# Moving the first sequence's back stage two steps, its picks three, z two and the turned weights four ahead, with one small scaling on ScalarE instead of VectorE

## Chip, cores and metric

One Trainium2 chip (trn2), the same program on its 8 cores, each with two of the sixteen sequences. The metric is the device time in microseconds (us) of the slowest core. Engines are called by name; in the profile TensorE is PE (weight loads PEld), VectorE DVE, ScalarE ACT, GpSimd POOL, SyncE SP.

## The reference, cut to what matters

```python
x = img_patches                                    # 16 x 256 x 256 float32
mod = (silu(c) @ wmod).reshape(16, 6, 1, 256)      # sa, ca, ga, sb, cb, gb; |ga|, |gb| kept at 0.25 or more
h = layernorm(x) * (1 + ca) + sa
x = x + ga * attention_part(h)
h = layernorm(x) * (1 + cb) + sb
x = x + gb * ffn_part(h)

def attention_part(x):
    h = gelu(x @ w_in.T + b_in)
    r = mamba(h, forward) + flip(mamba(flip(h), backward)) + h
    return (layernorm(r) * ln_g + ln_b) @ w_out.T + b_out

def mamba(x):                                      # inner width 512, 16 states, T = 256
    xi, z = split(x @ in_w.T)
    xi = silu(causal_conv_of_4_taps(xi))
    dtr, B, C = split(xi @ xproj.T)                # 128, 16, 16
    dt = softplus(dtr @ dt_w.T + dt_b)
    # for every channel d and state s: h[t] = exp(dt[t] * A[d,s]) * h[t-1] + dt[t] * xi[t] * B[t,s]
    y = sum_s(h[t] * C[t, s]) + xi * D
    return (y * silu(z)) @ out_w.T

def ffn_part(x):                                   # 8 experts, 64 atoms, 2048 entries, top 2
    logits = clip(x @ gate_w.T, -50, 50)
    rw, top = softmax of the two largest logits of each token
    weighted = (softmax(expert_atom_weights) @ atoms) * sigmoid(importance)      # 8 x 2048
    vals = sum_k(rw[:, k] * weighted[top[:, k]])                                 # tokens x 2048
    contrib = segment_sum(x[:, mask_idx % 256] * vals, mask_idx // 256)
    return x @ W.T + contrib
```

## The kernel before, in words

**Units and steps.** A core has two sequences, each with a forward and a backward scan: four units. A unit has 16 steps, one for each group of four states (`SQ`) of one block of 128 channels, so there are 64 steps s = 0 to 63. In step s:

- ScalarE writes the four decays exp(dt A) of 128x256 each into one of two PSUM buffers `decay_ps` (`decays`, L767; L765 zeroes the first column). They wait until the scan, or its product, two steps back has left the buffer.
- GpSimd writes u B into one of eight state buffers `h` (`times_b`, L559), which waits for `sum_done` of eight steps back.
- VectorE scans the 1024 elements (L1374). The result is multiplied by C, in even steps by VectorE (L1387), in odd steps by GpSimd (L571), there three steps late, behind its product with B of the step.
- TensorE sums the four states into `y_ps` with a unit matrix (`sum_states`, L1064; in a unit's first four steps with D xi, L1061), four steps late.

**What is hung onto the steps.** Each engine's program is one list in order. Tables say in which step an engine does a piece of other work: `PE_AT`, `ACT_AT`, `DVE_AT`, `POOL_AT` for the next unit's front (projections, conv, silu, softplus, z), counted from the step at which the unit before begins; `EXPERT_AT` in steps s for the weights of the experts; `BACK_AT` for the first sequence's back stage, counted from step 32. Within a step TensorE does first the front, then `entry_weights`, then `back`, and the sum of four steps back last. ScalarE does the step's decays first, then the front, the expert pieces and `back`. VectorE does scan and product, then `gate_y` (y times silu(z), L1405, in a unit's steps 3 and 5 for the unit before), conv (L1361), the expert pieces and `back`. An instruction that waits holds everything behind it on its engine.

**The work banks.** All of TensorE's other results go through two PSUM banks, `work_ps`. `bank_uses()` writes down the order of all uses from the tables; use i takes bank i % 2, and TensorE may start it (`bank_free`) when use i - 2 has been read by ScalarE or VectorE. Where the tables move, this order moves with them.

**Front pieces that are named later.** TensorE's projections for dt (L1043) and z (`inner`, L990); ScalarE's reading of them, `step_sizes` (softplus, L738, between two table loads, L890 and L653, in a unit's step 6) and `take_z` (L710); `silu_z` (L715, table load L866 for the last unit, in step `LAST_SILU` = 49).

**Expert weights.** `softmax_parts` on ScalarE in step 16 (L639: exponential of the 8x64 atom weights with its sum), `expert_scale` on VectorE in step 18 (L1531 reciprocal of the sum, L1532 scaling, L1533 reciprocal of a 128x128 tile), TensorE turns the 8x64 tile in step 24, VectorE copies it (L1632), TensorE mixes the atoms in step 25 (L1194), VectorE in step 27 weighs the entries and cuts them into three bf16 parts (`weigh_entries`: L1539, casts L1463, subtractions L1465, casts L1546), TensorE turns the result in four groups of four (step 41, L1203), and ScalarE copies each group (step 43, L648).

**Back stage of the first sequence.** join (TensorE, two tiles of tokens: L1078 and L1081), stats (VectorE), factors (GpSimd), norm (ScalarE, L774), turn, affine, attention output, residual (VectorE, L1411 and L1414) and statistics, second norm (`factors2`, `norm2`, `turn2`, `affine2`), a cut of the result into three bf16 parts (`cut`, `rest`, L803 and L1488), logits, `choose` on VectorE (L1419 to L1438), gates (`gap`, `weigh_gates`, L1444 to L1457), eight picks (TensorE, twelve matmuls each, L1124, copied by ScalarE two steps later, L833), turned gates, and in steps 64 to 67 values (L1141) and products (L1475). The second sequence's back stage follows after the loop, with the first one's last products between.

**DMAs.** SP loads B and C for each quarter of a unit (L463, L467) once the steps that used the buffer are through.

Of the kernel before, what the change touches and what calls it, by code (L numbers as in the profile page):

```python
# [27 lines left out]
ALU = mybir.AluOpType  # L28
ACT = mybir.ActivationFunctionType
# [34 lines left out]
SA, CA, GA, SB_, CB_, GB = range(6)  # L64


PE_AT = dict(turn_x=-12, w_in=-9, x0=-5, x1=-5, dtr=1, bc=2, dt0=3, dt1=4, z0=8, z1=9)
ACT_AT = dict(norm_x=-13, modulate=-10, gelu=-8, x0=-3, x1=-2, silu=1, dtr=3, bc=4, dt=6, z0=10, z1=11)
DVE_AT = dict(stats_x=-15, conv0=-1, conv1=-1)
POOL_AT = dict(factors_x=-12, inputs=12)  # L70

GATE_AT = (3, 5)

EXPERT_AT = dict(max=14, exp=16, scale=18, turn=24, copy=24, mix=25, weigh=27, turn_w=41, copy_w=43)

BACK_AT = dict(join=10, stats=11, factors=13, norm=13, turn=14, affine=15, attention=14, residual=16,
               factors2=18, norm2=18, turn2=18, affine2=20, cut=20, rest=20, cut2=21, rest2=21, logits=19,
               gates=20, gap=23, gates2=24, pick=22, copy_pick=24, turn_gate=30, copy_gate=32, value=32,
               product=32)
BACK_END = UNITS * STEPS + 16  # L80

# [80 lines left out]
def build(nc, x, smalls, w_in, in_w, xproj, dt_w, out_w, w_out, w_ffn, b_out, eaw, atoms, imp, idx, idx_row,  # L162
# [6 lines left out]
    with ExitStack() as ctx:  # L169
# [42 lines left out]
        eaw_sb = sb("eaw_sb", [E, A])  # L212
        eaw_s = sb("eaw_s", [E, 4])
# [27 lines left out]
        dt = [sb(f"dt{d}", [P, JB, T]) for d in (FWD, BWD)]  # L241
# [81 lines left out]
        soft_act = sem("soft_act")  # L323
# [310 lines left out]
        def _(act):  # L634
            def softmax_parts():

                act.wait_ge(experts_loaded, 16 * 3)
                act.wait_ge(soft_dve, 1)
                act.activation(eaw_sb[:], eaw_sb[:], ACT.Exp, bias=eaw_s[:, 0:1],  # L639
                               accum_out=eaw_s[:, 1:2]).then_inc(soft_act, 1)  # L640
                act.activation(imp_sb[:], imp_sb[:], ACT.Exp, scale=-1.0).then_inc(soft_act, 1)
                act.wait_ge(soft_act, 2)
                act.activation(imp_sb[:], imp_sb[:], ACT.Identity, bias=ones_col[:]).then_inc(soft_act, 1)

            def copy_weights():
                for i in range(NCH // 4):
                    made(act, f"turn_w{i}", 0)
                    act.activation(weighted_t[:, 4 * i:4 * i + 4, :],  # L648
                                   bank(f"turn_w{i}", 0).rearrange("p (c s) -> p c s", s=P), ACT.Copy)\
                        .then_inc(bank_read_act, 1)  # L650
# [272 lines left out]
            for s in range(STEPS * UNITS):  # L923
                decays(s // STEPS, s % STEPS)
                front(s)
                if s == EXPERT_AT["exp"]:
                    softmax_parts()
                if s == EXPERT_AT["copy_w"]:
                    copy_weights()
                back(s)  # L930
# [24 lines left out]
        def _(pe):  # L955
# [228 lines left out]
            def entry_weights(s):  # L1184
                if s == EXPERT_AT["turn"]:
                    bank_free(pe, "turn_e", 0)

                    pe.wait_ge(soft_dve, 2)
                    pe.transpose(bank("turn_e", 0)[0:A, 0:E], eaw_sb[:], ident[0:E, 0:E]).then_inc(bank_made, 1)
                if s == EXPERT_AT["mix"]:  # L1190
                    bank_free(pe, "mix", 0)
# [119 lines left out]
        def _(dve):  # L1311
            chained = [0]

            def chain(ins):

                chained[0] += 1
                ins.then_inc(dve_chain, 1)
                dve.wait_ge(dve_chain, chained[0])
# [209 lines left out]
            def expert_scale():  # L1528

                dve.wait_ge(soft_act, 3)  # L1530
                chain(dve.reciprocal(eaw_s[:, 2:3], eaw_s[:, 1:2]))  # L1531
                dve.tensor_scalar(eaw_sb[:], eaw_sb[:], eaw_s[:, 2:3], None, ALU.mult).then_inc(soft_dve, 1)  # L1532
                chain(dve.reciprocal(imp_sb[:], imp_sb[:]))  # L1533

            def weigh_entries():
# [186 lines left out]
```

## Time and profile before

| | us |
|---|---|
| median of 3 runs | 386.42 |
| lowest and highest | 385.55, 389.49 |
| the profiled execution's own time | 384.56 |
| its span (core 6, the slowest) | 382.8 |
| spans of the eight cores | 377.9 to 382.8 |
| busy: TensorE / VectorE / GpSimd / ScalarE | 303.2 / 300.0 / 262.7 / 217.0 |

The span is from the first to the last instruction; the execution's own time is 1.8 us more. Times of rows are counted from the span's start. A row of a timeline gives start, length (of several merged instructions: from the first start to the last end), engine, line, operation, output and inputs, form and count; in brackets the idle time before it and what ended it.

### The profile page before, as it was taken

Reading aid. Unit: us, or ns where it says so; the run is one execution under the profiler, and the core shown is the slowest. Engines: PE = TensorE matmul, PEld = TensorE weight load, DVE = VectorE, ACT = ScalarE, POOL = GpSimd, SP = SyncE. Lnnn points to the kernel's source line nnn. Section 1 sums busy time; section 2 is a strip of 40 time slices with the busy share of each in tenths; the row PEclk is TensorE's granted clock in tenths of the full one; section 3 lists DMA queues with packets and bytes.
Section 4 is the critical chain, followed back from the end, with each engine's and each line's share of the span. In section 5 each row is a group of like instructions: output and inputs, shape, how many; then the busy total and the mean of one; then the engine's idle time right before and its main releaser. Section 6 shows DMA issues by size and latency. Waiting matters only on the chain.

```text
span 382.8 us, 4398 instructions; the slowest of 8 cores (377.9 to 382.8 us)
## 1 busy us (share of the span) xinstructions
PE 303.2 (79%) x1479; PEld 244.8 (64%) x1479; DVE 300.0 (78%) x371; ACT 217.0 (57%) x477; POOL 262.7 (69%) x158
## 2 busy tenths in 40 slices
PE   2889561999758495999879598949199799989895
PEld 2766431888545383987668486738087688867684
DVE  2896769476899989479998819999999997834573
ACT  4366786787475295446777825955151742634471
POOL 5101974399999699279999959999655961920153
PEclk9999985899889697589999699966679899999999
DMA  7935008803213123003203312131203000000000
GB/s 188 298 116 162 8 0 200 193 11 103 74 37 110 33 76 100 15 0 110 110 11 101 115 55 68 41 110 37 76 0 98 1 0 2 1 2 1 11 31 29
DMA packets 9953, 26.17 MB, mean 68 GB/s; under 512 B 1157, under 2 KB 3592, under 8 KB 9738
## 3 DMA queue, kind: packets, MB, share of 16 engines
q1 hardware_dynamic: 9926, 25.88, 22.4%
q8 instruction: 12, 0.20, 0.2%
q14 instruction: 11, 0.09, 0.1%
q10 hardware_dynamic: 4, 0.00, 0.0%
HBM read 25.22 MB, written 0.66 MB: 68 GB/s over the span
## 4 chain that ended last, share of the span: by engine, by line
PE 32%; DVE 30%; ACT 13%; POOL 11%; issue 10%; DMA 2%; SPq 0%; DVEq 0%; POOLq 0%; ACTq 0%
PE y_ps L1064 9%; DVE decay_ps L1374 8%; POOL h L559 8%; DVE h L1374 6%; ACT decay_ps L767 5%; PE work_ps L1078 4%; PE work_ps L990 3%; DVE h L1387 3%; PE decay_ps L1162 3%; DVE xi L1361 3%; PE work_ps L1124 2%; POOL h L571 2%; PE work_ps L1194 2%; DMA h<-wmod_dram 2%; PE y_ps L1218 1%
## 5 line engine op out<-in xcount | busy, mean ns | idle before, releaser
L559 POOL TENSOR_TENSOR h<-u,bc_all 128x1024 f32<-128x1024 f32 x63 | 147.7, 2363 | 49.3 <-DVE bc_all L1612 26.1
L1064 PE MATMUL y_ps<-h,ident 128*128 128x256 f32 x512 | 132.5, 412 | 2.6 <-POOL h L571 2.6
L767 ACT ACTIVATE decay_ps<-dt,neg_a 128x255 f32<-128x255 f32 x256 | 105.9, 460 | 33.3 <-DVE h L1374 33.1
L1064 PEld LDWEIGHTS y_ps<-h,ident 128*128 128x128 f32 x512 | 105.9, 211 | 20.7 <-POOL h L571 3.0
L571 POOL TENSOR_TENSOR h<-h,bc_all 128x1024 f32<-128x1024 f32 x32 | 76.0, 2375 | 18.7 <-DVE h L1374 18.7
L1374 DVE TENSOR_TENSOR_SCAN h<-decay_ps,h 128x1024 f32<-128x1024 f32 x32 | 73.0, 2283 | 13.9 <-ACT decay_ps L767 9.3
L1374 DVE TENSOR_TENSOR_SCAN decay_ps<-decay_ps,h 128x1024 f32<-128x1024 f32 x32 | 73.0, 2281 | 9.6 <-ACT decay_ps L767 7.3
L1387 DVE TENSOR_TENSOR h<-decay_ps,bc_all 128x1024 f32<-128x1024 f32 x32 | 39.2, 1225 | 2.2
L1124 PE MATMUL work_ps<-h_part,col_pick 128*128 128x256 bf16 x192 | 25.5, 291 | 13.2 <-DVE h_part L1488 8.3
L990 PE MATMUL work_ps<-h_t,in_w_sb 128*128 128x256 f32 x112 | 27.9, 400 | 5.2 <-ACT z L710 4.1
L1124 PEld LDWEIGHTS work_ps<-h_part,col_pick 128*128 128x128 bf16 x192 | 19.3, 104 | 19.0 <-issue 8.7
L576 POOL TENSOR_TENSOR h<-first_picked,h 128x512 bf16<-128x512 f32 x8 | 10.6, 1348 | 28.2 <-ACT h L817 28.2
L990 PEld LDWEIGHTS work_ps<-h_t,in_w_sb 128*128 128x128 f32 x112 | 22.1, 200 | 9.1 <-ACT z L710 4.5
L765 ACT ACTIVATE decay_ps<-zeros 128x4 f32<-128x4 f32 x36 | 6.3, 174 | 37.5 <-DVE h L1387 33.9
L1162 PE MATMUL decay_ps<-row_pick,h 128*128 128x256 bf16 x192 | 22.5, 273 | 0.6 <-POOL h L576 0.6
L1002 PE MATMUL work_ps<-xi,xproj_sb 128*128 128x256 f32 (+1 forms) x48 | 14.7, 453 | 9.6 <-ACT xi L702 9.6
L1162 PEld LDWEIGHTS decay_ps<-row_pick,h 128*128 128x128 bf16 x192 | 18.6, 98 | 3.4 <-POOL h L576 1.1
L1061 PE MATMUL y_ps<-xi,diag_d 128*128 128x256 f32 x32 | 11.7, 454 | 8.7 <-DVE y_t L1405 8.7
L1002 PEld LDWEIGHTS work_ps<-xi,xproj_sb 128*128 128x128 f32 (+1 forms) x48 | 8.1, 184 | 15.5 <-issue 10.1
L1361 DVE SCALAR_TENSOR_TENSOR xi<-work_ps,small,xi 128x255 f32<-128x255 f32 (+2 forms) x36 | 15.4, 475 | 0.7 <-ACT xi L692 0.3
L1078 PE MATMUL work_ps<-out_w_sb,y_t 128*128 128x256 f32 x64 | 14.5, 379 | 0.0
L1043 PE MATMUL work_ps<-dtr_t,dt_w_sb 128*128 128x256 f32 x32 | 9.5, 427 | 5.3 <-ACT bc_raw L725 3.2
(184 smaller groups left out, 390.6 us busy)
## 6 DMA issues: line engine op xcount, KB each, us to landing
bc_all<-bc_scratch SPq DMA_DIRECT2D x31, 512.0 KB, 4.0
in_w_sb<-in_w_dram SPq DMA_DIRECT2D x4, 512.0 KB, 11.8
h<-wmod_dram SPq DMA_DIRECT2D x1, 1024.0 KB, 14.5
out_w_sb<-out_w_dram SPq DMA_DIRECT2D x1, 1024.0 KB
xproj_sb<-xproj_dram SPq DMA_DIRECT2D x1, 640.0 KB, 11.8
x_buf<-x_dram SPq DMA_DIRECT2D x2, 256.0 KB, 5.4
h<-wmod_dram SPq DMA_DIRECT2D x1, 512.0 KB, 6.2
dt_w_sb<-dt_w_dram SPq DMA_DIRECT2D x1, 512.0 KB, 12.2
```

Source lines behind the costliest of these rows:

```text
L559: pool.tensor_tensor(states(s), u[d][:, j:j + 1, :].broadcast_to([P, SQ, T]), b_all[:, q % 2], ALU.mult).then_inc(w_done, 1)
L571: pool.tensor_tensor(states(s), states(s), c_all[:, q % 2], ALU.mult).then_inc(pool_p_done, 1)
L767: last = act.activation(decay_ps[:, k % 2, i, lo:hi], dt[d][:, j, lo:hi], ACT.Exp, scale=neg_a[:, d, j, SQ * q + i:SQ * q + i + 1])
L990: last = pe.matmul(dst[:, jj, :], in_w_sb[:, d, f, o:o + P], h0_t[m][:, f, :], start=(f == 0), stop=(f == FB - 1))
L1002: last = pe.matmul(bank(name, un)[0:hi - lo, 0:T], xproj_sb[:, d, j, lo:hi], xi[d][:, j, :], start=(j == 0), stop=(j == JB - 1))
L1064: last = pe.matmul(y_ps[:, j, :], ident[:], states(s)[:, i, :], start=False, stop=(q == NQ - 1 and i == SQ - 1), skip_group_check=True)
L1078: pe.matmul(dst, y_t[d][:, j, tok], out_w_sb[:, d, j, :], start=(d == 0 and j == 0), stop=False, skip_group_check=True)
L1124: last = pe.matmul(halves(f"pick{g}", m)[:, jj, :], col_pick[:, f, c * P:(c + 1) * P], h2_part[:, i, f, :], start=(f == 0 and i == 0), sto ...
L1162: last = pe.matmul(out_bank(m, t), product_part[:, i, c, t * P:(t + 1) * P], row_pick[:, c, :], start=False, stop=(c == NCH - 1 and i == S ...
L1361: last = dve.scalar_tensor_tensor(out=xi[d][:, j, here], in0=src[:, j % 2, there], scalar=col(d, CW + TAPS * j + tap), in1=xi[d][:, j, her ...
L1374: dve.tensor_tensor_scan(row if by_pool(s) else decay, decay, row, 0.0, ALU.mult, ALU.add)\
L1387: dve.tensor_tensor(states(s), decay_ps[:, k % 2], c_all[:, q % 2], ALU.mult).then_inc(dve_p_done, 1)
```

## The change

The tables start z's projections in a unit's steps 6 and 7 instead of 8 and 9 and their copies in 8 and 9 instead of 10 and 11; the turned weights in step 37 instead of 41 and their copies in 39 instead of 43; every piece of the first sequence's back stage up to the turned gates two steps sooner (joins in step 40 instead of 42), the picks three (51 to 58 instead of 54 to 61, their copies 53 to 60 instead of 56 to 63). Values and products stay in steps 64 to 67. The 8x64 scaling leaves VectorE's `expert_scale` and becomes a copy with a scale on ScalarE, in step 20; TensorE's turn in step 24 waits for it, and VectorE signals after the first reciprocal.

```diff
--- before.py
+++ after.py
@@ -64,18 +64,18 @@
 SA, CA, GA, SB_, CB_, GB = range(6)
 
 
-PE_AT = dict(turn_x=-12, w_in=-9, x0=-5, x1=-5, dtr=1, bc=2, dt0=3, dt1=4, z0=8, z1=9)
-ACT_AT = dict(norm_x=-13, modulate=-10, gelu=-8, x0=-3, x1=-2, silu=1, dtr=3, bc=4, dt=6, z0=10, z1=11)
+PE_AT = dict(turn_x=-12, w_in=-9, x0=-5, x1=-5, dtr=1, bc=2, dt0=3, dt1=4, z0=6, z1=7)
+ACT_AT = dict(norm_x=-13, modulate=-10, gelu=-8, x0=-3, x1=-2, silu=1, dtr=3, bc=4, dt=6, z0=8, z1=9)
 DVE_AT = dict(stats_x=-15, conv0=-1, conv1=-1)
 POOL_AT = dict(factors_x=-12, inputs=12)
 
 GATE_AT = (3, 5)
 
-EXPERT_AT = dict(max=14, exp=16, scale=18, turn=24, copy=24, mix=25, weigh=27, turn_w=41, copy_w=43)
-
-BACK_AT = dict(join=10, stats=11, factors=13, norm=13, turn=14, affine=15, attention=14, residual=16,
-               factors2=18, norm2=18, turn2=18, affine2=20, cut=20, rest=20, cut2=21, rest2=21, logits=19,
-               gates=20, gap=23, gates2=24, pick=22, copy_pick=24, turn_gate=30, copy_gate=32, value=32,
+EXPERT_AT = dict(max=14, exp=16, scale=18, turn=24, copy=24, mix=25, weigh=27, turn_w=37, copy_w=39)
+
+BACK_AT = dict(join=8, stats=9, factors=11, norm=11, turn=12, affine=13, attention=12, residual=14,
+               factors2=16, norm2=16, turn2=16, affine2=18, cut=18, rest=18, cut2=19, rest2=19, logits=17,
+               gates=18, gap=21, gates2=22, pick=19, copy_pick=21, turn_gate=28, copy_gate=30, value=32,
                product=32)
 BACK_END = UNITS * STEPS + 16
 
@@ -642,6 +642,11 @@
                 act.wait_ge(soft_act, 2)
                 act.activation(imp_sb[:], imp_sb[:], ACT.Identity, bias=ones_col[:]).then_inc(soft_act, 1)
 
+            def scale_atom_weights():
+
+                act.wait_ge(soft_dve, 2)
+                act.activation(eaw_sb[:], eaw_sb[:], ACT.Copy, scale=eaw_s[:, 2:3]).then_inc(soft_act, 1)
+
             def copy_weights():
                 for i in range(NCH // 4):
                     made(act, f"turn_w{i}", 0)
@@ -925,6 +930,8 @@
                 front(s)
                 if s == EXPERT_AT["exp"]:
                     softmax_parts()
+                if s == EXPERT_AT["scale"] + 2:
+                    scale_atom_weights()
                 if s == EXPERT_AT["copy_w"]:
                     copy_weights()
                 back(s)
@@ -1185,7 +1192,7 @@
                 if s == EXPERT_AT["turn"]:
                     bank_free(pe, "turn_e", 0)
 
-                    pe.wait_ge(soft_dve, 2)
+                    pe.wait_ge(soft_act, 4)
                     pe.transpose(bank("turn_e", 0)[0:A, 0:E], eaw_sb[:], ident[0:E, 0:E]).then_inc(bank_made, 1)
                 if s == EXPERT_AT["mix"]:
                     bank_free(pe, "mix", 0)
@@ -1528,8 +1535,7 @@
             def expert_scale():
 
                 dve.wait_ge(soft_act, 3)
-                chain(dve.reciprocal(eaw_s[:, 2:3], eaw_s[:, 1:2]))
-                dve.tensor_scalar(eaw_sb[:], eaw_sb[:], eaw_s[:, 2:3], None, ALU.mult).then_inc(soft_dve, 1)
+                dve.reciprocal(eaw_s[:, 2:3], eaw_s[:, 1:2]).then_inc(soft_dve, 1)
                 chain(dve.reciprocal(imp_sb[:], imp_sb[:]))
 
             def weigh_entries():
```

## Rows read from the trace of the kernel before

**Rows 1.** The page's costliest groups: count, busy us, mean ns, idle before, releaser.
```profile
L559 POOL TENSOR_TENSOR h<-u,bc_all 128x1024 f32<-128x1024 f32 x63 | 147.7, 2363 | 49.3 <-DVE bc_all L1612 26.1
```

**Rows 2.** One line's instructions, L1374: ns min/median/max, first and last start.
```profile
L1374 DVE TENSOR_TENSOR_SCAN h<-decay_ps,h x32: 2271/2280/2291, 44.3 to 311.3; 128x1024 f32<-128x1024 f32 x32
```

**Rows 3.** Timeline of VectorE, 118 to 133 us: start us, us, engine, line.
```profile
119.65 0.14 DVE L1531 RECIPROCAL eaw_s<-eaw_s 8x1 f32<-8x1 f32 x1
119.83 6.32 DVE L1532 TENSOR_SCALAR eaw_sb<-eaw_sb,eaw_s 8x64 f32<-8x64 f32 x1
126.07 0.93 DVE L1533 RECIPROCAL imp_sb<-imp_sb 128x128 f32<-128x128 f32 x1
```

**Rows 4.** Timeline of GpSimd, 118 to 168 us, with idle time and releaser.
```profile
129.41 2.35 POOL L571 TENSOR_TENSOR h<-h,bc_all 128x1024 f32<-128x1024 f32 x1 [3.31 <-DVE h L1374]
...
163.81 2.35 POOL L559 TENSOR_TENSOR h<-u,bc_all 128x1024 f32<-128x1024 f32 x1 [8.15 <-PE y_ps L1064]
```

**Rows 5.** Timeline of ScalarE, 100 to 110 us.
```profile
103.84 0.33 ACT L639 ACTIVATE eaw_sb<-eaw_sb,eaw_s 8x64 f32<-8x64 f32 x1
```

**Rows 6.** Timeline of TensorE, 140 to 170 us.
```profile
149.31 3.78 PE L990 MATMUL work_ps<-h_t,in_w_sb 128*128 128x256 f32 x8 [4.13 <-ACT z L710]
153.03 6.99 PE L1194 MATMUL work_ps<-eaw_t,late 64*128 64x8 f32 x32
```

**Rows 7.** Windows: stretch, length, busy us (PE, PEld, DVE, ACT, POOL), clock, DMA.
```profile
153.10:160.00 6.90, 6.90 (x33) 6.88 (x33) 1.75 (x1) 3.84 (x10) 2.56 (x2) 0.50 0.05 22
```

**Rows 8.** Timeline of all engines, 6 to 9 us.
```profile
6.58 1.80 POOL L602 MEMSET first_picked<- 128x2048 f32 x1
...
7.85 0.86 DVE L1510 CAST ident_b<-ident 128x128 bf16<-128x128 f32 x1 [2.28 <-DMA idx_i<-idx_dram]
```

**Rows 9.** Timeline of VectorE, 158 to 185 us.
```profile
160.38 0.23 DVE L1463 CAST entry_part<-entry 128x128 bf16<-128x128 f32 x1
...
162.63 2.29 DVE L1374 TENSOR_TENSOR_SCAN decay_ps<-decay_ps,h 128x1024 f32<-128x1024 f32 x1
...
181.83 2.29 DVE L1374 TENSOR_TENSOR_SCAN decay_ps<-decay_ps,h 128x1024 f32<-128x1024 f32 x1
```

**Rows 10.** Timeline of ScalarE, 197 to 252 us.
```profile
200.51 1.57 ACT L738 ACTIVATE dt<-work_ps,small 128x256 f32<-128x256 f32 x4
...
243.04 1.28 ACT L866 ACT_TABLE_LOAD   x1
```

**Rows 11.** Timeline of TensorE, 190 to 240 us.
```profile
196.80 1.89 PE L1064 MATMUL y_ps<-h,ident 128*128 128x256 f32 x8
...
213.36 0.90 PE L1203 MATMUL work_ps<-ident,first_picked 128*128 128x128 f32 x4 [3.29 <-ACT z L710]
...
218.07 3.04 PE L1064 MATMUL y_ps<-h,ident 128*128 128x256 f32 x8
220.95 3.62 PE L1078 MATMUL work_ps<-out_w_sb,y_t 128*128 128x256 f32 x16
```

**Rows 12.** Timeline of GpSimd, 200 to 243 us.
```profile
206.49 4.68 POOL L559 TENSOR_TENSOR h<-u,bc_all 128x1024 f32<-128x1024 f32 x2
```

**Rows 13.** Timeline of VectorE, 212 to 252 us.
```profile
229.77 2.29 DVE L1374 TENSOR_TENSOR_SCAN decay_ps<-decay_ps,h 128x1024 f32<-128x1024 f32 x1
...
233.30 2.28 DVE L1374 TENSOR_TENSOR_SCAN h<-decay_ps,h 128x1024 f32<-128x1024 f32 x1
```

**Rows 14.** Timeline of all engines, 262 to 323 us.
```profile
264.04 1.85 DVE L1420 TENSOR_TENSOR hot<-lg,top 128x16 f32<-128x16 f32 x1
...
294.33 2.28 DVE L1374 TENSOR_TENSOR_SCAN h<-decay_ps,h 128x1024 f32<-128x1024 f32 x1
...
298.88 2.74 PE L1124 MATMUL work_ps<-h_part,col_pick 128*128 128x256 bf16 x12 [3.15 <-ACT first_picked L833]
...
313.69 2.36 POOL L571 TENSOR_TENSOR h<-h,bc_all 128x1024 f32<-128x1024 f32 x1 [3.01 <-DVE h L1374]
...
320.28 1.89 PE L1064 MATMUL y_ps<-h,ident 128*128 128x256 f32 x8
```

## The prediction, made before the changed kernel was run

> **What bounds the kernel now.** I read the page first, then one line's instructions, then the timelines of single engines. On the page the reader is to see what GpSimd does in every step: 63 products with B of 2.36 us [rows 1]. Every second step it adds a product with C of 2.35 us [rows 4], so a step costs it 1.5 x 2.35 = 3.5 us. VectorE's scans take 2.28 us [rows 2], and a scan with the product that it adds every second step 3.5 (229.77 to 233.30 [rows 13]): 5.7 for two steps. So two undisturbed steps take 7.0 us. The scans of the odd steps start from 44.3 to 311.3 [rows 2]: 31 double steps in 267 us, 8.6 each. The other 50 us lie in a few steps in which VectorE or TensorE stands still; this change touches those in steps 19, 28, 44, 53 and 57.
>
> Two rules are used below. GpSimd may be eight steps ahead of TensorE's sum (eight state buffers), so a hold on TensorE reaches the scans late, through the next product with B. A hold on VectorE costs the scans at once, but GpSimd goes on until it needs the missing scan: I call it dry then. All numbers are of core 6, the slowest; times after are worked forward with the durations of these rows.
>
> **Part 1, the scaling on ScalarE (step 18).** VectorE's reciprocal of 8x1 took 0.14 us, the scaling of 64 elements 6.32, the reciprocal of 128x128 0.93 [rows 3]. The scaling ended at 126.15, when GpSimd at last paused (129.41 less 3.31 is 126.10); GpSimd then stood 3.31 us for scan 19 [rows 4]. The small reciprocal ran under a busy GpSimd at its short price, so the long one keeps its own. On ScalarE the exponential of the same tile took 0.33 us [rows 5]; the scaling's new place, two steps on, hides it behind VectorE, and its reader is TensorE four steps later. If nothing hid it, it would cost 0.33. Scan 19 then starts at 120.8 instead of 127.0: 6.2 us for VectorE. GpSimd gains only its pause, 3.3: it can go on at 126.1.
>
> **Part 2, z two steps sooner (units 0 and 1).** In step 25 TensorE does z1, then the mix of the atoms. z1 had waited 4.13 us for ScalarE's copy of z0, and z1 and mix took 3.78 and 6.99 us [rows 6]; the granted clock of the mix was 0.50, the 1.2 GHz level [rows 7]. Behind them stood sum 21, and behind that GpSimd's product for step 29, idle 8.15 us [rows 4]. With z in steps 22 and 23 that wait is gone. Forward: scan 19 ends at 123.1, scan 20 125.9, its product 127.2, decays 22 129.0, a table load 1.3, dt's first half 131.1; there z0 starts, 3.8 us at the low level after the pause; sum 18 ends 137.2, z1 139.0, sum 19 141.2, turn 141.4, sum 20 143.2, the mix 146.7 (half of 6.99, as it would run at the full clock) instead of 160.0, sum 21 148.6. GpSimd has every input in time: eleven instructions from 126.1 take it to 151.7, and the product for step 29 starts there, 12 us sooner.
>
> But in step 27 VectorE weighs the entries: three casts with two subtractions between, three more casts, and that now falls where GpSimd is busy. Before, GpSimd was idle there and such a cast took 0.23 us [rows 9]. Beside a busy GpSimd a cast of the same size took 0.86 us in the prologue, and ended (8.71) only after GpSimd's memset (8.38) [rows 8]; a tensor_tensor of 16 elements took 1.85 us in the choice [rows 14]. So I let each be held by one GpSimd instruction of 2.34. VectorE reaches the weighing at 149.3; GpSimd has six left before it needs scan 29 (inputs, B of 29 and 30, C of 27, B of 31 and 32) and is dry at 163.5. Bounds of the weighing: 2.6 us if nothing is held, 16.5 if the first cast waits for the dry point. I take 15.0, one GpSimd instruction each: scan 28 at 164.3, against 162.63. GpSimd is 13 us ahead then, and VectorE cannot use it: scan 32 starts at 180.9 against 181.83 [rows 9], **0.9 sooner**. The Trainium skill, SBUF — State Buffer, section "Who interferes with whom", says that casts in a two-port mode, and VectorE instructions with two SBUF inputs against a reading GpSimd, block each other for a whole instruction. By that rule the weighing is held as here and the sum stays; by the idle rows alone it would be the first rival's.
>
> In unit 0 the new order puts z0 and z1 ahead of the second sequence's input projection in step 7, whose bank then waits for ScalarE's copy of z0. Scan 9 comes some 3.8 us later, but VectorE has 3.3 us of waiting for GpSimd before scan 13, and only 0.1 is left. Bounds 0 and 0.5. The picks' queues on SP and GpSimd get no new instruction.
>
> **Part 3, turned weights, z and joins (steps 37 to 42).** Turning the weights takes two banks twice. In step 37 TensorE waits for dt's copies, ScalarE's step 38 (200.51 [rows 10], now 0.9 sooner; read at 200.4), turns two groups, and waits for ScalarE's step 39, in which the turned weights are copied: after the second table load and decays 39, at 204.1. Before, the wait was in step 41: groups from 213.36, sum 37 at 218.07, 3.04 us long [rows 11]. Behind the waiting instruction stand sum 33 and all after it. Sum 33 had ended at 198.7 [rows 11], and GpSimd wanted it at 206.49 [rows 12]; now: last group 206.6, sum 33 209.6 (3.04). Then z0 1.7, sum 34 2.2, z1 1.7, sum 35 2.2: 217.4. A join takes 3.6 for its sixteen products [rows 11] and 0.3 for the four behind them, and two end at 225.2, so the statistics at 226.1 and scan 42 there. Before, scan 44 started at 229.77 [rows 13]; two scans and a product (5.7, as above) lie between, so **2.0 late, 2.9 lost**. GpSimd is later: its B 44 waits for sum 36 (227.1), then C 41, inputs, B 45: scan 45 at 236.6 against 233.30 [rows 13], 3.3 late. Bounds of this loss: 0, if the joins came ahead by as much as the steps, and 2.9 + 7.8, if TensorE also ran z, sums and joins at half rate. I take the middle course of the rows: only sum 33 slow, as sum 37 was.
>
> **Part 4, the rest of the back stage, two steps sooner.** The residuals fall in step 46 and meet GpSimd a little more kindly: scan 49 is 2.3 late. ScalarE's silu of the last z stays in step 49 (243.04 [rows 10], two loads of 1.28 and 1.06 between), but now stands behind the norms of step 48, which wait for GpSimd's factors: decays 50 come 2.4 later still. The choice (step 50) is held until GpSimd is dry at 268.3, and ends at 270.4. The first pick starts at 275.8, so sum 47 is there at 280.8; GpSimd is dry in the gates of step 54 at 293.9. Scan 55 starts at 295.7 and scan 57 at 301.2, against 294.33 [rows 14]: **6.9 late**. Bounds: 2.3, if both holds keep their old length, and 9.
>
> **Part 5, picks three steps sooner.** Before, TensorE was last at the end of the loop: its sixth pick waited 3.15 us for ScalarE's copy, which stood behind the gates, and then picks, sums and values followed without a gap up to 322.17, though GpSimd's last product was there at 316.05 [rows 14]. 316.05 and a sum of 1.9 make 318.0: TensorE was 4.2 us behind. With the picks out of the last five steps that is gone; at 325.0 TensorE and GpSimd arrive nearly together. The last scan ends at 320.5, C 63 at 323.0, sum 63 at 325.2 against 322.17. Behind it the 60.6 us of the tail have nothing of the change but a gate copy long done.
>
> **The sum.** At the scans -0.9 to scan 32, +2.9 to 44, +1.3 to 45, -1.0 to 49, +4.6 to 57: +6.9. Less 3.9 to 4.2 that TensorE was behind: **3.0 us more**. The profiled execution took 384.56 us (its span 382.77), 1.9 under the median of the runs. On the median: 386.4 + 3.0 = **389.4**.
>
> **Rivals.**
> (a) Casts and subtractions in the weighing are not held; it costs 2.6. For it: no row has just these beside a busy GpSimd. Against: rows 8 and 14. Scan 28 starts at 151.9, then GpSimd sets the pace and all is 11.6 us sooner than forecast: 377.8.
> (b) The losses of parts 3 and 4 don't come: the joins keep their lead and the holds their lengths. The scans are 0.9 sooner and TensorE's 4.2 are gained too: 386.4 - 5.1 = 381.3. For it: GpSimd had 7.8 us to spare for sum 33. Against: the hold is 11 long by my count.
> (c) Slower: TensorE, idle from 195.5 to 200.4 and again to 204.7, stays at half rate through z, sums and joins. It costs up to 7.8 on the chain of the joins, taken as 4.6: 394.0. For it: before, groups and sum ran slow for 7 us after such a pause [rows 11]; against: the joins after them ran at full rate. It decides from where the clock isn't back before join 0.
>
> **Chances.** Forecast 0.50, its own range 385 to 393; (a) 0.12; (b) 0.18; (c) 0.20. Within 1%, about what a measurement tells from nothing, is 382.6 to 390.3. Faster: (a) 0.12, two thirds of (b) 0.12, a little of the forecast 0.01: 0.25. Slower: nearly all of (c) 0.19, the upper part of the forecast 0.14: 0.33. Same: 0.42. The range leaves out (a) and the last of (c): 379.5 to 395.
>
> **What would show it.** Step 18 has no VectorE instruction over 1 us. The mix ends near 147 at the full clock. Casts and subtractions of the weighing take some 2.3 us each; short ones mean (a). Sum 33 ends near 209, the second join near 225; at 221 or before it is (b). Scan 57 starts near 301, and sum 63 stands right behind GpSimd's last product. The forecast is wrong if scan 32 starts before 178 or scan 45 before 234.

## The result, and the profile after

The changed kernel took 395.9 us in the median (394.67 to 398.13, four runs), the kernel before, beside it, 386.0: a ratio of 1.0276, 95% interval 1.0203 to 1.0348. That is **9.9 us slower**. The prediction had said 3.0 slower, 389.4, with a range to 395.0; the time lies 0.9 above the range. In some executions four of the cores, or all, run at a lower granted clock and the time is longer: the medians take in all executions, the ratios leave these out, and the profiles of runs 2 and 11 below are of such executions.

The first view gives the cores. Core 2 ended last, but its scan 1 already came 4.5 us later than on core 6 (48.96 against 44.46); such late starts, at 47 or later, stand in six of the thirteen profiles here, none of them that of the kernel before. So rows of after are read on core 6, the core on which the rows of before were read.

```profile
core 2: 396.2 us, clock 0.875
...
core 6: 390.5 us, clock 0.892
...
die 0 (median of its cores): 394.5 us, clock 0.882
die 1 (median of its cores): 390.2 us, clock 0.889
```

I cut both profiles at the same scans. The table gives the median of the eight cores in us, and beside it core 6 with what the prediction said for it. (Each number is a difference of two starts or ends in the timelines; L1381 is the scan, L1071 the sum. The lag is from the end of scan 63 to the end of sum 63.)

| stretch | before, median | after, median | core 6, before to after | predicted |
|---|---|---|---|---|
| to scan 1 | 44.3 | 45.7 | +0.1 | 0 |
| scan 1 to 18 | 70.9 | 71.2 | -1.7 | 0 |
| scan 18 to 32 | 64.4 (61.8 to 65.6) | 65.3 | -0.1 | -0.9 |
| scan 32 to 45 | 51.2 | 56.7 | +5.3 | +4.2 |
| scan 45 to 57 | 61.0 | 65.0 | +4.0 | +3.6 |
| scan 57 to 63 | 17.0 | 17.0 | 0.0 | 0 |
| the lag | 8.6 | 9.4 | +0.8 | -3.9 |
| behind sum 63 | 60.0 | 60.0 | -0.7 | 0 |

Core 6 lost 7.7 us. The loop's loss is close to the forecast; the gain of 3.9 at its end did not come.

**The start of the loop.** The timeline of VectorE, 118 to 126 us: both reciprocals are short, the scaling is gone, and scan 19 starts at 119.13 (before, the scaling alone took 6.32 [rows 3]). On ScalarE the scaling took 0.33.

```profile
118.11 0.14 DVE L1538 RECIPROCAL eaw_s<-eaw_s 8x1 f32<-8x1 f32 x1
118.17 0.92 DVE L1539 RECIPROCAL imp_sb<-imp_sb 128x128 f32<-128x128 f32 x1
119.13 2.29 DVE L1381 TENSOR_TENSOR_SCAN h<-decay_ps,h 128x1024 f32<-128x1024 f32 x1
```
```profile
120.19 0.33 ACT L648 ACTIVATE eaw_sb<-eaw_sb,eaw_s 8x64 f32<-8x64 f32 x1
```

The mix, in TensorE's timeline from 134 to 148 us and in the view of windows, answers to [rows 6, 7]: 3.73 us at the 2.4 GHz level (clock 1.00), not 6.99 at 1.2 GHz, and over at 143.3 instead of 160.0.

```profile
139.55 3.73 PE L1201 MATMUL work_ps<-eaw_t,late 64*128 64x8 f32 x32
```
```profile
139.60:143.20 3.60, 3.60 (x33) 3.60 (x32) 3.60 (x2) 2.90 (x8) 3.60 (x3) 1.00 0.27 65
```

Then the weighing: VectorE's timeline, 143 to 165 us, and GpSimd's, 118 to 168 us. One cast, 0.23 us long in [rows 9], stands for 14.45, until GpSimd has run six more instructions and has nothing left (156.88 + 4.64 = 161.52). What follows is short. So the mix ends 16.7 us sooner on TensorE, and no scan has anything of it: scan 28 starts at 163.62, before at 162.63.

```profile
147.15 14.45 DVE L1470 CAST entry_part<-entry 128x128 bf16<-128x128 f32 x1
161.63 0.29 DVE L1472 TENSOR_TENSOR entry<-entry,entry_part 128x128 f32<-128x128 f32 x1
161.96 0.23 DVE L1470 CAST entry_part<-entry 128x128 bf16<-128x128 f32 x1
...
163.62 2.29 DVE L1381 TENSOR_TENSOR_SCAN decay_ps<-decay_ps,h 128x1024 f32<-128x1024 f32 x1
```
```profile
147.64 2.37 POOL L540 TENSOR_TENSOR u<-dt,xi 128x1024 f32<-128x1024 f32 x1
...
156.88 4.64 POOL L559 TENSOR_TENSOR h<-u,bc_all 128x1024 f32<-128x1024 f32 x2
```

**The middle.** TensorE's timeline, 192 to 240 us, for [rows 11]: two waits in the turned weights, a slow sum 33 behind them, z and two sums at full rate, and the joins from 217.72. GpSimd, for [rows 12], waits 7.86 us for sum 33. VectorE, for [rows 13], starts scan 45 (236.96) 3.7 us later than before.

```profile
199.84 1.94 PE L1210 MATMUL work_ps<-ident,first_picked 128*128 128x128 f32 x8 [4.97 <-ACT dt L743]
203.97 1.97 PE L1210 MATMUL work_ps<-ident,first_picked 128*128 128x128 f32 x8 [2.19 <-ACT weighted_t L653]
...
206.59 3.53 PE L1071 MATMUL y_ps<-h,ident 128*128 128x256 f32 x8
...
217.72 3.62 PE L1085 MATMUL work_ps<-out_w_sb,y_t 128*128 128x256 f32 x16
```
```profile
210.20 2.36 POOL L559 TENSOR_TENSOR h<-u,bc_all 128x1024 f32<-128x1024 f32 x1 [7.86 <-PE y_ps L1071]
```
```profile
226.54 2.29 DVE L1381 TENSOR_TENSOR_SCAN decay_ps<-decay_ps,h 128x1024 f32<-128x1024 f32 x1
...
236.96 2.29 DVE L1381 TENSOR_TENSOR_SCAN h<-decay_ps,h 128x1024 f32<-128x1024 f32 x1 [1.16 <-POOL h L559]
```

**The picks, the gates and the end of the loop.** The timeline of all engines, 275 to 332 us, for [rows 14]. The first pick's input makes TensorE wait 9.77 us and with it GpSimd, which waits 6.70 for the sum behind that pick. In the gates VectorE is then held until GpSimd is dry (292.58 + 2.27 = 294.85). At the end TensorE does wait where the prediction let it run on: values 2 and 3 wait 2.13 us for VectorE's products (L1482), which stand behind the last scan; the sum behind them runs slow (3.44), and sum 63 ends at 330.59.

```profile
275.99 2.72 PE L1131 MATMUL work_ps<-h_part,col_pick 128*128 128x256 bf16 x12 [9.77 <-DVE h_part L1495]
...
282.00 2.35 POOL L559 TENSOR_TENSOR h<-u,bc_all 128x1024 f32<-128x1024 f32 x1 [6.70 <-PE y_ps L1071]
```
```profile
292.58 2.27 DVE L1456 TENSOR_TENSOR gate<-hot 128x16 f32<-128x16 f32 x1
...
301.94 2.28 DVE L1381 TENSOR_TENSOR_SCAN h<-decay_ps,h 128x1024 f32<-128x1024 f32 x1
...
318.94 2.28 DVE L1381 TENSOR_TENSOR_SCAN h<-decay_ps,h 128x1024 f32<-128x1024 f32 x1
321.14 2.62 DVE L1482 TENSOR_TENSOR first_picked<-work_ps,first_picked 128x512 f32<-128x512 f32 x4
...
321.86 0.39 PE L1148 MATMUL work_ps<-gate_t,weighted_t 128*128 128x256 bf16 x2 [2.13 <-DVE first_picked L1482]
...
322.82 3.44 PE L1071 MATMUL y_ps<-h,ident 128*128 128x256 f32 x8
...
328.70 1.89 PE L1071 MATMUL y_ps<-h,ident 128*128 128x256 f32 x8
```

### The profile page after: what moved, and what is told of

Read it like the earlier page. It is cut to its first block, busy times and chain, and to the rows that moved or that the text cites. A ratio compares the mean times of both kernels' runs of the same rounds, so it can differ in the third digit from the quotient of the medians.

```text
span 396.2 us, 4398 instructions; the slowest of 8 cores (387.4 to 396.2 us)
## 1 busy us (share of the span) xinstructions
PE 307.0 (77%) x1479; PEld 244.8 (62%) x1479; DVE 307.0 (77%) x370; ACT 217.5 (55%) x478; POOL 262.4 (66%) x158
## 4 chain that ended last, share of the span: by engine, by line
DVE 36%; PE 26%; POOL 14%; issue 12%; ACT 10%; DMA 2%; SPq 0%; DVEq 0%; POOLq 0%
POOL h L559 8%; DVE decay_ps L1381 8%; DVE h L1381 6%; PE y_ps L1071 6%; POOL h L571 4%; DVE xi L1368 4%; PE work_ps L1085 3%; ACT decay_ps L772 3%; DVE entry_part L1470 3%; PE work_ps L997 3%; PE decay_ps L1169 3%; DMA h<-wmod_dram 2%; DVE h L1394 2%; PE work_ps L1022 2%; PE y_ps L1225 1%
## 5 line engine op out<-in xcount | busy, mean ns | idle before, releaser
L1071 PE MATMUL y_ps<-h,ident 128*128 128x256 f32 x512 | 135.5, 421 | 5.0 <-DVE h L1394 2.8
L1071 PEld LDWEIGHTS y_ps<-h,ident 128*128 128x128 f32 x512 | 108.8, 216 | 24.8 <-DVE h L1394 3.2
L1381 DVE TENSOR_TENSOR_SCAN h<-decay_ps,h 128x1024 f32<-128x1024 f32 x32 | 73.1, 2283 | 19.2 <-ACT decay_ps L772 17.0
L1381 DVE TENSOR_TENSOR_SCAN decay_ps<-decay_ps,h 128x1024 f32<-128x1024 f32 x32 | 73.0, 2283 | 12.3 <-ACT decay_ps L772 10.0
L1131 PE MATMUL work_ps<-h_part,col_pick 128*128 128x256 bf16 x192 | 24.4, 282 | 13.4 <-DVE h_part L1495 9.8
L1009 PE MATMUL work_ps<-xi,xproj_sb 128*128 128x256 f32 (+1 forms) x48 | 17.2, 516 | 17.2 <-ACT xi L707 17.2
L997 PE MATMUL work_ps<-h_t,in_w_sb 128*128 128x256 f32 x112 | 26.6, 387 | 3.9 <-ACT dt L743 2.8
L1009 PEld LDWEIGHTS work_ps<-xi,xproj_sb 128*128 128x128 f32 (+1 forms) x48 | 9.3, 211 | 24.3 <-issue 20.1
L819 ACT ACTIVATE h<-first_picked 128x512 bf16<-128x512 f32 x8 | 4.9, 624 | 16.9 <-PE y_ps L1071 13.4
L1085 PEld LDWEIGHTS work_ps<-out_w_sb,y_t 128*128 128x128 f32 x64 | 12.0, 190 | 1.5
```

The lines of the kernel that those rows point to most:

```text
L997: last = pe.matmul(dst[:, jj, :], in_w_sb[:, d, f, o:o + P], h0_t[m][:, f, :], start=(f == 0), stop=(f == FB - 1))
L1009: last = pe.matmul(bank(name, un)[0:hi - lo, 0:T], xproj_sb[:, d, j, lo:hi], xi[d][:, j, :], start=(j == 0), stop=(j == JB - 1))
L1071: last = pe.matmul(y_ps[:, j, :], ident[:], states(s)[:, i, :], start=False, stop=(q == NQ - 1 and i == SQ - 1), skip_group_check=True)
L1085: pe.matmul(dst, y_t[d][:, j, tok], out_w_sb[:, d, j, :], start=(d == 0 and j == 0), stop=False, skip_group_check=True)
L1131: last = pe.matmul(halves(f"pick{g}", m)[:, jj, :], col_pick[:, f, c * P:(c + 1) * P], h2_part[:, i, f, :], start=(f == 0 and i == 0), sto ...
L1381: dve.tensor_tensor_scan(row if by_pool(s) else decay, decay, row, 0.0, ALU.mult, ALU.add)\
```

## The experiments

Eleven kernels in three groups; the kernel before ran beside each group (medians 385.8, 384.2 and 390.7), so across groups the ratios count. The stretches, in us, are cut as in the table above: medians of the eight cores of the profiled run, for run 2 of cores 4 to 7.

| kernel | us | ratio to before (interval) | 18 to 32 | 32 to 45 | 45 to 63 | lag |
|---|---|---|---|---|---|---|
| before | | | 64.4 | 51.2 | 78.0 | 8.6 |
| after | 395.9 | 1.028 (1.020 to 1.035) | 65.3 | 56.7 | 82.0 | 9.4 |
| run 1: before, scaling only | 377.7 | 0.981 (0.973 to 0.990) | 58.2 | 51.1 | 77.9 | 8.5 |
| run 2: before, scaling and z | 385.9 | 1.002 (0.998 to 1.006) | 65.5 | 48.6 | 79.0 | 8.5 |
| run 3: after, GpSimd held | 384.3 | 1.001 (0.997 to 1.004) | 54.5 | 55.9 | 81.6 | 9.1 |
| run 4: after, sums first | 394.9 | 1.025 (1.017 to 1.033) | 65.1 | 56.8 | 81.7 | 5.5 |
| run 5: after, weights late | 389.0 | 1.016 (1.004 to 1.028) | 65.0 | 48.2 | 81.9 | 7.7 |
| run 6: after, picks late | 393.3 | 1.028 (1.017 to 1.038) | 65.3 | 55.8 | 76.4 | 10.0 |
| run 7: after, scaling on VectorE | 396.8 | 1.039 (1.032 to 1.046) | 67.3 | 56.7 | 82.0 | 9.3 |
| run 8: after, last SiLU sooner | 394.5 | 1.034 (1.026 to 1.041) | 65.2 | 55.9 | 81.5 | 9.2 |
| run 9: after, three mended | 371.7 | 0.954 (0.947 to 0.961) | 54.5 | 48.4 | 77.6 | 9.9 |
| run 10: the same, sums first | 373.4 | 0.958 (0.951 to 0.965) | 54.4 | 47.5 | 77.4 | 9.4 |
| run 11: scaling only, sums first | 383.4 | 0.976 (0.964 to 0.987) | - | - | - | - |

**1. The kernel before with the scaling on ScalarE, nothing else.**

```diff
+            def scale_atom_weights():
+                act.wait_ge(soft_dve, 2)
+                act.activation(eaw_sb[:], eaw_sb[:], ACT.Copy, scale=eaw_s[:, 2:3]).then_inc(soft_act, 1)
...
-                dve.tensor_scalar(eaw_sb[:], eaw_sb[:], eaw_s[:, 2:3], None, ALU.mult).then_inc(soft_dve, 1)
```

> The kernel before with part 1 alone (the 8x64 scaling on ScalarE). Theory (VectorE instructions that need GpSimd to pause are what the change loses by): scan 19 starts 6.2 us sooner, z1 still waits for z0's copy in step 26, the mix is still late enough that GpSimd is idle when VectorE weighs the entries, so the weighing keeps its 2.6 us and scan 28 its gain of about 6. Nothing later changes: 386.0 - 6 = 380. Rival (GpSimd sets the pace, VectorE's gain is not used): only GpSimd's 3.3 us of pause are gained, or less: 383 to 386.

Measured 377.7, ratio 0.981: this part alone brings about 7 us, one more than expected; 6.2 of them stand between scans 18 and 32 (64.4 to 58.2). The weighing fell where GpSimd was nearly through: its first cast took 0.65 us on core 6, not 14.45.

**2. The same and z two steps sooner.**

```diff
-PE_AT = dict(... z0=8, z1=9)
+PE_AT = dict(... z0=6, z1=7)
-ACT_AT = dict(... z0=10, z1=11)
+ACT_AT = dict(... z0=8, z1=9)
```

> The kernel before with parts 1 and 2 (scaling on ScalarE, z two steps sooner), turned weights, back stage and picks as before. Theory: the weighing falls where GpSimd is busy, its first cast takes some 14 us, scan 28 starts at 163 to 164 on every core. At the joins 1 to 2 us are gained, as z no longer holds the turned weights: 383, and 3 us slower than the scaling alone. Rival (z sooner is good, the loss lies in the back stage): faster than the scaling alone, under 379.

Measured 385.9, where 383 was expected: z sooner gives the whole gain back. Scans 18 to 32 take 65.5 as after; on seven cores the casts and subtractions of the weighing were held, on core 3, where they fell on GpSimd's last instruction, the first cast took 1.01 us, the others were short, and the stretch took 56.9 (read in that core's timeline). So the loss hangs on the weighing, not on z's own work. Between 32 and 45 z sooner wins 2.5.

**3. After, with GpSimd waiting for the weighing before its inputs of step 28.**

```diff
                     if name == "inputs":
+                        if un == 2:
+                            pool.wait_ge(weights_made, 1)
                         inputs(un)
```

> The changed kernel, but GpSimd waits before its inputs product of step 28 until VectorE has weighed the entries. Theory: GpSimd stands still for about 3 us and VectorE's weighing takes 2.6 instead of 16.7: scan 28 near 150.5 instead of 163.6, scan 32 11 us sooner, and all that follows: 395.9 - 11 = 385. Rival (the steps behind it absorb it, the loss is TensorE's hold in step 37): 393 or more.

Measured 384.3, some 10.5 us less than after by the ratios. VectorE's timeline, 147 to 154 us, shows the same casts short, and scan 28 at 150.87:

```profile
148.59 0.26 DVE L1472 CAST entry_part<-entry 128x128 bf16<-128x128 f32 x1
...
150.87 2.29 DVE L1383 TENSOR_TENSOR_SCAN decay_ps<-decay_ps,h 128x1024 f32<-128x1024 f32 x1
```
```profile
151.03 2.36 POOL L540 TENSOR_TENSOR u<-dt,xi 128x1024 f32<-128x1024 f32 x1 [2.27 <-DVE first_picked L1554]
```

GpSimd stood idle for 2.27 us (its timeline, 140 to 160 us); what was bought with it is VectorE's wait of 14. This shows the hold. It also shows what the changes ahead of scan 32 are worth without it: the stretch takes 54.5 us, 9.9 less than before. The scaling alone had brought 6.2 of that (run 1), so the sooner z and mix bring 3.7 more.

**4. After, with the sums ahead of the values in steps 64 to 67.**

```diff
-                back(s)
                 if s < STEPS * UNITS + SUM_LAG:
                     sum_states(s - SUM_LAG)
+                back(s)
```

> The changed kernel, but in steps 64 to 67 TensorE does the sum of four steps back ahead of the two values. Theory (at the end TensorE waits for VectorE's products, because values 2 and 3 stand ahead of sum 61 and need a bank that VectorE empties only after its last scan): sum 63 ends 3.7 us sooner, 392.2. Rival (TensorE has too much work at the end, whatever the order): no change, 395.9 within 1.

The lag fell from 9.4 to 5.5, so with the picks out of the way it was the values in front of the sums that held them. But the expected 392.2 did not come: the total moved by about 1, which the intervals do not tell from nothing. TensorE's timeline on core 6: sum 63 starts at 326.72, and the join behind the loop at 331.50, waiting for VectorE's gate (L1412), 8.4 us after the end of the last scan against 10.9 after the change. The last values and the FFN's matmuls (L1158) now stand behind the sum, and the stretch behind sum 63 took 63.3 us, not 60.0. Of these 3.3 us 1.3 lie ahead of the join (2.9 us from the end of sum 63 to the join, 1.6 after the change); where the others go no run shows. One thing that differs on core 6 is the granted clock in the view of windows: 1.00 from 344 to 350 us after the change, 0.72 from 343.5 to 349.5 here.

```profile
326.72 1.89 PE L1071 MATMUL y_ps<-h,ident 128*128 128x256 f32 x8
...
331.50 1.75 PE L1085 MATMUL work_ps<-out_w_sb,y_t 128*128 128x256 f32 x7 [0.72 <-DVE y_t L1412]
```

**5. After, with the weights turned behind the joins.**

```diff
-EXPERT_AT = dict(... turn_w=37, copy_w=39)
+EXPERT_AT = dict(... turn_w=45, copy_w=46)
```

> The kernel after, with one thing moved: the weights are turned in step 45 and copied in step 46, behind the joins, instead of in steps 37 and 39 ahead of them. After it TensorE stood 4.97 and 2.19 us in step 37 and sum 33 ran slow. Theory (the prediction's part 3): these two waits are what makes the joins late; without them scan 45 starts some 3 us sooner in the course of the loop (23.5 us after scan 41 and less, instead of 22.9 from a late start: read it as scan 45 less scan 32, 56.8 us after, about 53.5 here), and the total is 392 to 393.5 against the kernel after's 395.9. Rival 1: the hold is hidden anyway, because the joins wait for the scans in front of them: scan 45 less scan 32 stays at 56 to 57 and the total at 395.5 to 396.5. Rival 2: the weights' banks now hold the tiles behind the joins (step 45 and on) and cost there what they save: scan 45 sooner, but scan 57 as late, 395 to 397.

Measured 389.0, and 48.2 us from scan 32 to 45: 8.5 less than after, where 3 were expected. The theory had it too small, and both rivals fall, as scans 45 to 63 took no longer for it (81.9). The total shows it less sharply, since the intervals of 1.016 and 1.028 overlap; but the stretch took 46.7 to 48.4 on the eight cores here, and 55.2 to 56.8 after the change. TensorE's timeline on core 6 shows the joins at 210.88, after scan 32 had come 1.6 us later than in the kernel after (217.72): 8.5 sooner in the loop's own time. The scans behind them follow one to one.

```profile
201.39 3.61 PE L997 MATMUL work_ps<-h_t,in_w_sb 128*128 128x256 f32 x8 [2.72 <-ACT dt L743]
...
210.88 3.62 PE L1085 MATMUL work_ps<-out_w_sb,y_t 128*128 128x256 f32 x16
```

So in the stretch's +5.5 the turned weights cost 8.5, and z and the joins together won 3.0. Most of the 3.0 is z's: run 2, with z sooner and joins and weights at their old places, already stands at 48.6. What the sooner joins win by themselves is not shown.

**6. After, with the picks at their old place.**

```diff
-gates=18, gap=21, gates2=22, pick=19, copy_pick=21,
+gates=18, gap=21, gates2=22, pick=22, copy_pick=24,
```

> The kernel after, with the six picks and their copies three steps later, in the steps that they had before the change, relative to the loop (pick 22, copy 24). The prediction put the time by which TensorE was late at the end of the loop (4.2 us) to the picks. My theory now: sum 61 stands behind values that wait for a bank which VectorE empties only behind the last scan, so the sum 63 ends some 8.5 to 9.5 us after the end of the last scan wherever the picks are; picks late gives back or costs only what they hold in steps 51 to 57, 0 to 2 us: total 394 to 397, sum 63 ends 8.5 to 10 us after the last scan's end. Rival (the prediction's reason): with the picks in the last steps TensorE falls some 4 us further behind: sum 63 ends 12 to 14 us after the last scan, total 399 to 401.

The lag rose by 0.6 only, to 10.0, where the prediction's reason asked for 4. That does not clear the picks yet: with them late TensorE has no wait before sum 63 (timeline of core 1, from 309.93), so its own work makes the lag here, and it is as long as the values' wait had made it. Run 10 takes the two apart. And scans 45 to 63 took 76.4 instead of 82.0, more than the 0 to 2 that I had expected. GpSimd's timeline on core 1 shows what is gone: the wait of 6.70 for the sum behind the first pick. Its two products with B run on here (5.12 for two, 4.68 without any wait).

```profile
275.07 5.12 POOL L559 TENSOR_TENSOR h<-u,bc_all 128x1024 f32<-128x1024 f32 x2
```

In the gates VectorE is held up to L1453, and what follows is short (timeline of core 1), as GpSimd is dry at 288.5, some 6 us sooner:

```profile
286.46 2.08 DVE L1453 TENSOR_TENSOR hot<-hot,soft 128x16 f32<-128x16 f32 x1
...
288.65 0.17 DVE L1455 TENSOR_TENSOR hot<-hot,soft 128x16 f32<-128x16 f32 x1
```

In the total it shows as 2.6 in the medians and as nothing in the ratio, whose interval is 2% wide; some cores of its profile began late (scan 1 at up to 48.6), and scans 1 to 18, where this edit moves nothing, took 72.8 us in the median instead of 71.2. What the picks cost is therefore taken from the stretch.

**7. After, with the scaling back on VectorE.**

```diff
+                chain(dve.reciprocal(eaw_s[:, 2:3], eaw_s[:, 1:2]))
+                dve.tensor_scalar(eaw_sb[:], eaw_sb[:], eaw_s[:, 2:3], None, ALU.mult).then_inc(soft_dve, 1)
-                dve.reciprocal(eaw_s[:, 2:3], eaw_s[:, 1:2]).then_inc(soft_dve, 1)
```

> The kernel after, with the scaling of the atom weights back on VectorE (tensor_scalar of 64 elements behind the small reciprocal), all else as after. Theory: VectorE's scaling waits again until GpSimd pauses (6.3 us), and VectorE comes 6.2 us later to the weighing; but there it waits for GpSimd's dry point in any case, and that is only 3.3 us later. So about half of the 6.2 is charged: scan 28 at about 167 instead of 163.6, total 398.5 to 399.5. Rival 1: the first scaling's wait is hidden wholly by the long one in the weighing: 395.5 to 396.5. Rival 2: the two holds add up: scan 28 at 169.8, total 402.

Scans 18 to 32 took 67.3, 2.0 more than after; on the six cores on which the weighing was held 66.3 to 68.7, on the other two, where it fell into a pause of GpSimd, 61.0. That, and scan 28 at 166.70 on core 6, is near the theory's half charge; the total (+0.9 in medians, 1.1% in ratios) does not tell it from rival 1. The scaling is worth 7 us in the kernel before and some 1 to 4 here. VectorE's timeline on core 2 shows the hold in its other form, one GpSimd instruction for each of VectorE's:

```profile
155.44 2.40 DVE L1463 CAST entry_part<-entry 128x128 bf16<-128x128 f32 x1
157.87 2.33 DVE L1465 TENSOR_TENSOR entry<-entry,entry_part 128x128 f32<-128x128 f32 x1
160.24 2.26 DVE L1463 CAST entry_part<-entry 128x128 bf16<-128x128 f32 x1
162.53 5.21 DVE L1546 CAST first_picked<-entry_part 128x384 f32<-128x384 bf16 x3
```

**8. After, with the last SiLU in step 47.**

```diff
-LAST_SILU = 49
+LAST_SILU = 47
```

> The kernel after, with the last SiLU of z two steps sooner (step 47 instead of 49), as everything else of the first sequence's back stage already is. The prediction's part 4 said that the SiLU, left where it was, stands behind the norms of step 48 and makes the decays of step 50 late. Theory: the 2.65 us in which VectorE stood ahead of scan 50 go, and 1.5 to 2.5 of them reach the end: total 393.4 to 394.4. Rival: VectorE then waits the same time for GpSimd in the choice of step 50, which ends when GpSimd is dry: scan 51 and the total do not move, 395.4 to 396.4.

Scan 50 came 2.7 us sooner behind scan 49 (2.20 against 4.93), and by scan 51 all but 0.2 of it was gone (17.24 against 17.46); scans 45 to 63 took 81.5 instead of 82.0. The rival is right: the choice waits until GpSimd is dry, whenever VectorE comes. The 1.4 less in the total come with a ratio no lower than after's, so they are no gain.

**9. After, with 3, 5 and 6 together.**

> The kernel after with three things mended together: GpSimd waits for the weighing before its inputs of step 28, the weights are turned in step 45 and copied in step 46, and the picks and their copies stand three steps later (22 and 24). Theory: the three losses lie one behind the other and add up, because each was seen as a stretch of its own: scan 32 at about 170.5 (from the run with GpSimd held), scan 45 less scan 32 at 48 (from the run with the weights late), scan 63 less scan 45 at 76.4 (from the run with the picks late), so scan 63 starts at about 295 instead of 319.3 and the total is 372 to 374, against 395.9 for the kernel after and 377.7 for the one with the scaling alone. Rival: what one mending frees is taken up by the next wait (VectorE then comes to the choice and the gates with GpSimd further ahead, or the other way round), and the total is 376 to 382.

Measured 371.7, ratio 0.954: every stretch came as in the single runs (54.5 and 48.4), only the last is 77.6, not 76.4. The losses add up, the rival falls, and this version beats both kernels: 4.6% under the kernel before and, by the ratios, 2.8% under the scaling alone.

**10. The same with the sums first.**

> The same three mendings, and in steps 64 to 67 the sums stand ahead of the values, as in the run with the sums first. Theory: the join behind the loop starts 2 to 2.5 us sooner after the last scan, and as there only about 1 of it reaches the end: total 371 to 373. Rival: nothing reaches the end, as TensorE's clock in the tail takes it back: within 0.5 of the kernel with three mendings.

Measured 373.4, ratio 0.958 against 0.954, the intervals overlap: no gain. Behind sum 63 it took 62.6 us instead of 60.0.

The lag tells more than the total here. With the picks late, the sums first take only 0.5 off it (9.9 to 9.4); with the picks three steps sooner they took 3.9 off (run 4). TensorE's timeline on core 6, 284 to 310 us, shows why: from 291.58 to the end of sum 63 it waits for nothing, though the last scan had ended at 295.73.

```profile
291.58 7.07 PE L1073 MATMUL y_ps<-h,ident 128*128 128x256 f32 x32
...
303.26 1.89 PE L1073 MATMUL y_ps<-h,ident 128*128 128x256 f32 x8
```

So picks in the last steps do keep TensorE some 4 us behind, as the prediction had it, and the values' wait alone does the same. Each hides the other.

**11. The scaling alone with the sums first.**

> The kernel before with the scaling on ScalarE and, in steps 64 to 67, the sums ahead of the values; z, back stage, weights and picks as before. Theory: the picks stand in the last steps here, so TensorE has more ahead of sum 63 than after the change, and of the lag of 8.6 us behind the last scan some 2 go; total 375.5 to 377 against 377.7 with the scaling alone. Rival: no gain, 377.5 to 378.5.

Ratio 0.976 (0.964 to 0.987) against 0.981 (0.973 to 0.990): not told apart, so it stays open whether the sums first are worth anything there. The spans of its profiled cores lie 9 us apart (373.7 to 383.1), so its stretches are not read.

## Why the prediction was wrong

**The step that failed** is part 5. It took TensorE's 4.2 us behind GpSimd's last product as a backlog made by the picks, and let it vanish with them: -3.9. It measured +0.8: the last scan ended at 321.22 (320.5 forecast), but sum 63 at 330.59, not at 325.2. The backlog was there and did go: values 0 and 1 ran at 317.40, 3.8 us before the last scan ended (before, at 313.34, about with its end). What part 5 left out is that each of the four groups of values stands ahead of a sum, and the second needs a bank that VectorE empties only behind the last scan. With the backlog gone, the lag is this chain: products, values, sum 61, values, sum 62, values, sum 63. The lags of five kernels take the two causes apart:

| lag, us | values first | sums first |
|---|---|---|
| picks late | 10.0 and 9.9 (runs 6 and 9) | 9.4 (run 10) |
| picks sooner | 9.4 (after) | 5.5 (run 4) |

(Runs 9 and 10 have the held GpSimd and the late weights besides, which lie earlier in the loop.) Either cause alone gives nearly the whole lag, and only without both does it fall, by the 3.9 that the prediction had booked. Run 4 shows that even then the total has next to nothing of it. On core 6 this one term is off by 4.7, and 4.7 lie between 3.0 and 7.7; the errors of the others cancel. The second cause could be read from the kernel: values and products stayed in steps 64 to 67, and a bank is free only when VectorE has read it.

**The other 2.2 us** between 7.7 and 9.9 come, by my reading, from the choice of core. The prediction was worked out on the slowest core of before. It took the most of the eight from scan 1 to 18 (71.9, the median 70.9) and from 18 to 32 (65.6, the median 64.4), the second with the mix at half rate [rows 7]. After, no core was better than 63.0 there, since the hold in the weighing sets its end. So core 6 won 1.8 in these two stretches, where the medians lost 1.2. This is read from the profiles; no run isolates it, and the later start (scan 1 at 45.7 in the median, before at 44.3) may have a part in the 2.2.

**Part 1** was right: 6.2 us off VectorE, 0.33 on ScalarE. Run 1 shows its worth alone, about 7.

**Part 2** was right in place and size (scan 28 at 164.3 forecast, 163.62 measured; scan 32 at 180.9 and 180.18), and its form was not: I let six casts and two subtractions be held by one GpSimd instruction each, and one cast was held by six. (Eight such holds of 2.34 would make 18.7; the 15.0 of the sum fits the six instructions that GpSimd had left.) Its upper bound, that the first cast waits for the dry point, was what happened on core 6. The result is the same because the dry point ends both. The Trainium skill, SBUF — State Buffer, section "Who interferes with whom", says that when VectorE runs in a two-port mode, which a cast can, whoever of it and GpSimd issues first has the shared ports for the whole instruction. The trace agrees as far as the held cast is over only after an instruction of GpSimd has ended (161.60 and 161.52); that one instruction is all it waits for is not so, with 14.45 us across six of them here. Rival (a) fell, but it named the prize: with GpSimd out of the way the stretch took 54.5, 10.8 less.

**Part 3**: sum 33 ended at 210.1 (209.6 forecast) and the second join at 225.7 (225.2); scan 45 came at 236.96 (236.6). The waits were where I had them. Against the same kernel without them (run 5) they cost 8.5 us; rival (b), no loss, falls. Rival (c) fell too: of sums, z and joins only sum 33 ran at the low level (clock 0.50 from 206.6 to 209.6), and z and joins took 1.89 and 3.62.

**Part 4**: from scan 45 to 57 core 6 lost 4.0, 3.6 were forecast (scan 57 at 301.94 against 301.2). What I had not seen is whose cost it is: run 6 gives 5.6 us to the picks, which I had down as a gain, and run 8 next to nothing to the SiLU, which I had down as a loss.

**The range** left out that the one gain in the sum might not come: 389.4 + 4.7 + the core's 2.2 is 396.3, beside 395.9 measured: the upper end of 395.0 allowed for one of the two at most.

## What to carry to other kernels

A wait in front of the bound engine is not worth its length but what the next fixed point leaves of it: here the point at which GpSimd runs dry swallowed what the sooner mix had won, and one wait on GpSimd's side made the stretch 10.8 us shorter. Before a backlog is booked as a gain, follow each instruction in it to what it would wait for without the backlog; two causes of one delay hide each other, and taking one away shows nothing. And work out a change on a core that is typical of before as well as on the slowest, for the slowest may be slow for a reason that the change removes only there.

## What the hardware showed unexpectedly

A VectorE cast of 128x128 that met a busy GpSimd waited for one of its instructions in some places and for several in others, in one and the same execution of the kernel after: the first cast of the weighing took 14.45 us on core 6, 9.31 on core 5 and 1.78 on core 3. Where it was short, most of the casts and subtractions behind it were held one by one, as in run 7 (2.40, 2.33 and 2.26 us). The stretch from scan 18 to 32 hardly knows the difference: 65.5 us on core 6, 65.0 on core 5, and 63.0 on core 3, where GpSimd paused twice for a sum (0.38 and 0.48 us). And of the 2.27 us of a tensor_tensor of 128x16 in the gates, 2.10 are the hold: without it the same operation took 0.17 (run 6).
